# Keys and values two chunks ahead in a cross attention scan, with the biases moved

## What was changed

Keys and values of a chunk now have one of two sets of two PSUM banks (the value product uses the first bank of the set before the keys do). In the turn of chunk c, TensorE projects chunk c + 2, subtracts the high part of it, and subtracts the middle part of chunk c + 1. Loads and masking are one chunk further ahead. Bias and mask rows of four key blocks are one product of 504 columns, from a 128-row operand that GpSimd fills for each chunk; it was one product of 126 columns for each block. The column of valid flags of the values is written by GpSimd, and the bias of V is added after the division, where the transposed result is copied from PSUM. Half of the query stores are issued by ACT. The diff, cut (names of semaphores and tiles, and the preparation of the bias operand, are left out):

```diff
+                def kbank(s, b):
+                    return ps[:, KB0 + 2 * s + b, 0:4 * KC]
+                def vbank(s):
+                    return ps[0:KC, KB0 + 2 * s, 0:D]
...
-                    eng.dma_start(valid[:, s, :], a["valid"][bass.ds(off, KC), :].rearrange("k o -> o k")
-                                  ).then_inc(chunk_in[s], 16)
+                    eng.dma_start(valid[:, s, :], a["valid"][bass.ds(off, KC), :]).then_inc(chunk_in[s], 16)
+                def store_queries(eng, part, half):
+                    for n0 in range(len(Q_PARTS)):
+                        if Q_PARTS[n0] == part:
+                            r = ROWS * half + DK * n0
+                            eng.dma_start(q_dram[r:r + DK].rearrange("d p s -> (d p) s"),
+                                          qp[64 * half:64 * half + 64, part, :]).then_inc(q_written, 16)
...
                     def prepare(c, s, loads):
                         pool.wait_ge(chunk_in[s], loads)
                         pool.sem_inc(pool_passed, 1)
                         nc.gpsimd.tensor_scalar(unmasked[:, s, :], mask_b[:, s, :], 0.0, 0.0, ALU.is_equal,
                                                 ALU.is_equal).then_inc(unmasked_ready, 1)
-                        pool.wait_ge(unmasked_ready, c + 1)
+                        nc.gpsimd.tensor_scalar(row_mask[:, s, :], mask_b[:, s, :], 0.0, row_const[:, 2:3],
+                                                ALU.is_equal, ALU.is_le).then_inc(unmasked_ready, 1)
+                        pool.wait_ge(unmasked_ready, 2 * c + 1)
                         nc.gpsimd.tensor_tensor(ctx_m[:, s, :], ctx_in[:, s, :], unmasked[:, s, :], ALU.mult)
-                        nc.gpsimd.tensor_scalar(rows_m[0:5, s, :], unmasked[0:5, s, :], const[0:5, C_ROW4:C_ROW4 + 1],
-                                                None, ALU.max).then_inc(masked, 1)
+                        pool.wait_ge(unmasked_ready, 2 * c + 2)
+                        nc.gpsimd.tensor_tensor(rows_m[:, s, :, :],
+                                                row_mask[:, s, :].unsqueeze(1).broadcast_to([P, 4, KC]),
+                                                own_block[:, :].unsqueeze(2).broadcast_to([P, 4, KC]),
+                                                ALU.mult).then_inc(masked, 1)
+                    def ones(s):
+                        nc.gpsimd.tensor_copy(vv[:, s, :, DK:DK + 1],
+                                              valid[:, s, :].unsqueeze(1).broadcast_to([KC, H, 1])
+                                              ).then_inc(ones_ready, 1)
                     def keep(c, s):
...
                     _, m = counts(pool)
-                    prepare(0, 0, 48)
-                    prepare(1, 1, 48)
+                    for c in range(2):
+                        prepare(c, c, 48)
+                        ones(c)
+                    pool.wait_ge(k_in_psum, 2)
+                    prepare(2, 0, 96)
                     pool.wait_ge(k_ready, 2)
                     nc.gpsimd.tensor_copy(k_first[:, :, :].rearrange("p n k -> p (n k)"), k_out[:, 0, :]
                                           ).then_inc(copied, 1)
                     keep(0, 0)
                     def body(c, s):
-                        pool.wait_ge(k_in_psum, c * 2 + 2)
+                        pool.wait_ge(kv_written[s], (c - s) * 16 + 48)
                         pool.sem_inc(pool_passed, 1)
-                        prepare(c + 2, s, (c - s) * 24 + 96)
+                        pool.wait_ge(last_copied, c * 2 + 2)
+                        pool.sem_inc(pool_passed, 1)
+                        ones(s)
                         keep(c + 1, 1 - s)
+                        pool.wait_ge(k_in_psum, c * 2 + 4)
+                        pool.sem_inc(pool_passed, 1)
+                        prepare(c + 3, 1 - s, (c + s) * 24 + 96)
...
+                    sp.wait_ge(bias_cleared, 2)
+                    for i in range(4):
+                        r = slice(32 * i, 32 * i + 5)
+                        sp.dma_start(bias_in[r, :, :], a["bkx"][:, i:NP:4, :]).then_inc(bias_in_ready, 16)
+                        sp.dma_start(row_const[r, :], a["consts"][0:5, C_BA:C_ROW4 + 1]).then_inc(bias_in_ready, 16)
...
+                    sp.wait_ge(ones_ready, 1)
+                    sp.wait_ge(v_in_psum, 1)
+                    load_chunk(sp, 2, 0)
                     for part, ready in ((0, (q_high, 2)), (1, (q_mid, 2)), (2, (q_parts_ready, 2))):
                         sp.wait_ge(*ready)
-                        for half in range(2):
-                            for n0 in range(len(Q_PARTS)):
-                                if Q_PARTS[n0] == part:
-                                    r = ROWS * half + DK * n0
-                                    sp.dma_start(q_dram[r:r + DK].rearrange("d p s -> (d p) s"),
-                                                 qp[64 * half:64 * half + 64, part, :]).then_inc(q_written, 16)
+                        store_queries(sp, part, 0)
                     sp.wait_ge(q_written, 2 * (len(Q_PARTS) + 1) * 16)
                     sp.dma_start(q_all[:, :, 0:QB], q_dram[:, :, 0:QB]).then_inc(q_first_in, 16)
-                    sp.dma_start(q_all[:, :, QB:S], q_dram[:, :, QB:S]).then_inc(q_loaded, 16)
                     def store(c, s):
                         sp.wait_ge(k_ready, c * 2 + 2)
@@ -493,12 +520,17 @@
                     sp.wait_ge(v_ready, 1)
                     sp.dma_start(v_dram[0], vv[:, 0, :, :].rearrange("k h d -> k (h d)")).then_inc(kv_written[0], 16)
+                    sp.wait_ge(q_first_in, 16)
+                    sp.dma_start(q_all[:, :, QB:S], q_dram[:, :, QB:S]).then_inc(q_loaded, 16)
                     def body(c, s):
-                        sp.wait_ge(masked, c + 1)
+                        sp.wait_ge(masked, c + 2)
                         sp.sem_inc(sp_passed2, 1)
-                        sp.wait_ge(v_in_psum, c + 1)
+                        sp.wait_ge(ones_ready, c + 2)
                         sp.sem_inc(sp_passed2, 1)
-                        load_chunk(sp, c + 2, s)
+                        sp.wait_ge(v_in_psum, c + 2)
+                        sp.sem_inc(sp_passed2, 1)
+                        load_chunk(sp, c + 3, 1 - s)
                         store(c + 1, 1 - s)
...
-                    def split(c, s, free):
-                        for b in range(2):
-                            act.wait_ge(k_in_psum, c * 2 + (b + 1))
-                            act.sem_inc(act_passed, 1)
-                            nc.scalar.copy(k_high[:, b, :], kbank(b)).then_inc(high_ready, 1)
-                        for b in range(2):
-                            act.wait_ge(rest_in_psum, c * 2 + (b + 1))
-                            act.sem_inc(act_passed, 1)
-                            nc.scalar.copy(k_mid[:, b, :], kbank(b)).then_inc(mid_ready, 1)
+                    act.wait_ge(q_parts_ready, 2)
+                    for part in range(3):
+                        store_queries(act, part, 1)
+                    def high(c, s, b):
+                        act.wait_ge(k_in_psum, c * 2 + (b + 1))
+                        act.sem_inc(act_passed, 1)
+                        nc.scalar.copy(k_high[:, b, :], kbank(s, b)).then_inc(high_ready, 1)
+                    def mid(c, s, b):
+                        act.wait_ge(rest_in_psum, c * 2 + (b + 1))
+                        act.sem_inc(act_passed, 1)
+                        nc.scalar.copy(k_mid[:, b, :], kbank(s, b)).then_inc(mid_ready, 1)
+                    def low(c, s, b):
+                        act.wait_ge(low_in_psum, c * 2 + (b + 1))
+                        act.sem_inc(act_passed, 1)
+                        nc.scalar.copy(k_out[:, s, 4 * KC * b:4 * KC * b + 4 * KC], kbank(s, b)).then_inc(k_ready, 1)
+                    def take_v(c, s):
                         act.wait_ge(v_in_psum, c + 1)
                         act.sem_inc(act_passed, 1)
-                        free()
-                        nc.scalar.copy(vv[:, s, :, :].rearrange("k h d -> k (h d)"), ps[0:KC, VB, 0:H * (DK + 1)]
+                        act.wait_ge(ones_ready, c + 1)
+                        act.sem_inc(act_passed, 1)
+                        nc.scalar.copy(vv[:, s, :, 0:DK], vbank(s).rearrange("k (h d) -> k h d", d=DK)
                                        ).then_inc(v_ready, 1)
-                        for b in range(2):
-                            act.wait_ge(low_in_psum, c * 2 + (b + 1))
-                            act.sem_inc(act_passed, 1)
-                            nc.scalar.copy(k_out[:, s, 4 * KC * b:4 * KC * b + 4 * KC], kbank(b)).then_inc(k_ready, 1)
                     _, m = counts(act)
-                    split(0, 0, lambda: None)
+                    for c in range(2):
+                        take_v(c, c)
+                        for b in (1, 0):
+                            high(c, c, b)
+                        if c == 0:
+                            for step in (mid, low):
```

(165 more changed lines are left out.)

12 lines of the change are left out of this document (6 added, 6 removed).

## The computation

```python
# x: (1, 1024, 128), context: (1, 6404, 128), mask: (1, 1, 6404), 16 heads of 8
q = (layernorm(x) @ Wq.T + bq)          # per head
k = (context @ Wk.T + bk)
v = (context @ Wv.T + bv)
scores = q @ k.T / sqrt(8)
scores = where(mask == 0, -1e9, scores)
y = softmax(scores) @ v                 # then @ Wo.T + bo
x = x + tanh(g_xattn) * y
x = x + tanh(g_ffn) * transformer_block(layernorm(x))
```

## Where the time went without the edit

| what | us |
|---|---|
| time, median of 3 (794.18 to 797.48) | 794.25 |
| profiled execution, own time | 794.36 |
| its span | 792.5 |
| PE busy (share) | 642.6 (81%) |
| DVE busy (share) | 475.1 (60%) |
| ACT busy (share) | 390.1 (49%) |
| POOL busy (share) | 280.5 (35%) |
| first stage, 36 to 116 us: one reduction of a score group, DVE | 1.207 |
| there: one product of bias and valid flags for V, PE (16 passes, 4.0 us in all) | 0.332 |
| there: one masking product of the context, POOL | 0.450 |
| there: one mask row operation (5 partitions), POOL | 0.595 |
| there: one copy of values for keeping, POOL | 0.305 |
| there: ACT copies of keys, high, middle, last part, each | 0.578, 0.582, 0.592 |

### One profiled run, no edit

The page is one execution under the profiler, slowest core; times in us unless marked ns, Lnnn a source line. Parts: engine busy times, 40 slices in busy tenths (PEclk is TensorE's granted clock), DMA queues, the critical chain, the costliest instruction groups (busy, mean ns, idle before and its releaser), DMA issues. The chain is left out here.

```text
span 792.5 us, 16977 instructions
## 1 busy us (share of the span) xinstructions
PE 642.6 (81%) x5334; PEld 398.9 (50%) x5334; DVE 475.1 (60%) x765; ACT 390.1 (49%) x910; POOL 280.5 (35%) x278
## 2 busy tenths in 40 slices
PE   2588872699799889968663896999998768999995
PEld 1455551344344434422222574555555747888884
DVE  5255555488578768820008686777775346666665
ACT  1234340376477656756761113665555126666663
POOL 7422234600000000000002275554444019888883
PEclk9689895699799989977997898999999869999998
DMA  4721111832123132311212000000000026555530
GB/s 117 185 79 48 48 47 52 193 90 89 38 87 114 36 92 89 89 37 51 54 54 68 0 1 0 2 0 2 1 1 1 1 75 212 174 176 179 182 136 27
DMA packets 46881, 57.96 MB, mean 73 GB/s; under 512 B 12470, under 2 KB 40667, under 8 KB 46832
## 3 DMA queue, kind: packets, MB, share of 16 engines
q1 hardware_dynamic: 45136, 54.60, 23.3%
q0 software_dynamic: 1696, 2.74, 1.6%
HBM read 51.17 MB, written 6.06 MB: 72 GB/s over the span
## 5 line engine op out<-in xcount | busy, mean ns | idle before, releaser
L274 DVE TENSOR_REDUCE mx<-ps 128x8 f32<-128x1008 f32 x160 | 189.8, 1205 | 97.1 <-PE ps L257 96.7
L944 ACT ACTIVATE probs<-ps 126x512 f32<-126x512 f32 x320 | 171.8, 596 | 112.5 <-PE ps L852 110.8
L861 PE MATMUL ps<-probs,v_two 126*9 126x256 f32 x1152 | 94.3, 401 | 12.2 <-ACT probs L944 12.2
L852 PE MATMUL ps<-q_all,k_two 64*126 64x256 bf16 x576 | 90.2, 307 | 15.7 <-DMA v_two<-v_scratch 9.1
L1648 POOL TENSOR_TENSOR scaled<-silu,c_rows 128x512 f32<-128x512 f32 x64 | 82.7, 1293 | 35.3 <-DMA c_rows<-expert_weight_scratch 17.8
L1313 POOL TENSOR_TENSOR pn<-pw,recips 128x1024 f32<-128x1024 f32 x32 | 60.6, 1892 | 64.4 <-DVE recips L1342 64.4
L1288 ACT ACTIVATE pw<-ps,neg_m 128x256 f32<-128x256 f32 x128 | 58.9, 473 | 48.5 <-DVE neg_m L1328 48.5
L852 PEld LDWEIGHTS ps<-q_all,k_two 64*126 64x126 bf16 x576 | 46.6, 139 | 66.7 <-issue 32.8
L244 POOL DMA_DIRECT2D q_all<-neg_p x12 | 6.5, 545 | 197.8 <-DVE neg_p L304 197.8
L1611 ACT ACTIVATE silu<-ps 128x512 f32<-128x512 f32 x64 | 38.2, 599 | 50.9 <-PE ps L1375 46.9
L1667 DVE TENSOR_TENSOR ps<-scaled,ps 128x512 f32<-128x512 f32 x64 | 44.6, 696 | 30.9 <-POOL scaled L1648 30.9
(11 more groups left out here) (237 smaller groups left out, 1126.8 us busy)
## 6 DMA issues: line engine op xcount, KB each, us to landing
c_rows<-expert_weight_scratch SPq DMA_DIRECT2D x32, 512.0 KB, 4.0
k_two<-k_scratch SPq DMA_DIRECT2D x36, 252.0 KB
k_one<-k_scratch SPq DMA_DIRECT2D x27, 252.0 KB, 2.6
w_raw<-in_W_up SPq DMA_DIRECT2D x32, 128.0 KB, 3.0
v_two<-v_scratch SPq DMA_DIRECT2D x36, 70.9 KB
k_scratch<-k_out SPq DMA_DIRECT2D x10, 252.0 KB
w_raw<-in_W_down SPq DMA_DIRECT2D x32, 64.0 KB, 3.1
q_scratch<-qp SPq DMA_DIRECT2D x12, 128.0 KB, 2.4
```

What stands on the lines that cost most here:

```text
L274: nc.vector.tensor_reduce(mx[:, s, :, 2 * g:2 * g + 2, :].rearrange("p a n t -> p a (n t)"), ps[:, b:b + 2, 0:4 * KC].rearrange("p b (n k) ...
L852: last = nc.tensor.matmul(ps[0:KC, bank, QB * jj:QB * jj + QB], k_tile(r, 2 * g + jj), q_all[r, 2 * g + jj, q2:q2 + QB], start=True, stop= ...
L861: last = nc.tensor.matmul(ps[32 * j:32 * j + DK + 1, AC + g // 2, QB * (g % 2):QB * (g % 2) + QB], v_tile(head_of(g, j // 2, j % 2)), prob ...
L944: nc.scalar.activation(probs[:, g % 2, 2 * b:2 * b + 2, :].rearrange("k h q -> k (h q)"), ps[0:KC, s2_bank(stage, 2 * g + b), :], ACT.Exp) ...
```

## Measured

Slower: a run takes 2.3% more time than it did.

The changed kernel took 814.52 us (median of 4, 812.58 to 816.52) against 795.87 us before; the ratio is 1.0229, with a 95% interval of 1.018 to 1.0278. It is slower; whether by more than 2% stays open.

What follows compares the result with a forecast made beforehand. GpSimd's preparation behind the key copy was to bind: 38.5 + 8 x 9.1 + 6.4 = 117.7 against 120.5, 2.8 us less, plus 0.5 at the next stage's start, giving about 791 us, range 782 to 799.

Steps and rivals of the forecast that it cites:

- That GpSimd would bind, and through which chain: First stage, GpSimd: key copy, value copy, masks and products precede TensorE's next turn; 4.4 us, with waits 4.5.
- That the keys are complete 4.0 us into a turn at the higher clock and 5.2 at the lower: First stage: V, one bank, then three ACT copies complete the keys; with GpSimd's chain, a turn of 8.5 to 9.7 us.
- That TensorE would idle over 2 us per turn and fall to the lower clock: First stage: TensorE idle over 2 us per turn, lower clock expected as after an earlier 1.84 us idle; 9.1 us taken.
- a high and a low case: Turn length in the first stage: 8.5 to 9.7 us, with keys complete at the higher or lower clock; 9.1 taken.
- That the first turn begins 2 us later: Start of the first stage: about 2 us later, as half a second chunk comes before it; 38.5 in the sum.
- That the last scores come 6.4 us into the last turn: End of the first stage: the last scores wait only for the key copy, 6.4 us into the last turn.
- That the removed bias products, 2.0 us a turn, save time on TensorE: First stage, TensorE: eight bias products removed, 18.1 us over nine turns, 2.0 each, though partly under the weight loads.
- The rival of the forecast: GpSimd preparation costs 1 us more per turn and the clock stays low: 10.7 us a turn, about 804; slower 0.19.

## Looking back

### Why the prediction was wrong

The forecast was 791 us, faster; the measured time is 814.52 us, 2.3% slower.

The main cause: in the changed kernel TensorE begins a turn only when GpSimd has prepared the masks of a later chunk, GpSimd does that only after it has copied the keys just finished, and ScalarE finishes those keys late, as its copies wait for both banks. TensorE then stands idle for 3.37 us in each turn from the second on, and with that idle time the granted clock goes down, so the keys of the next turn are later still. Eight turns took 11.21 us each instead of 9.32, which is 15.1 of the 19.4 us by which the first stage ended later; a first score 5.1 us later, and a last turn 0.8 us shorter, make up the rest. Putting the preparation ahead of the key copy, and nothing else, brought the time to 792.62 us; letting ScalarE wait for one bank at a time, and nothing else, to 795.05 us; both together to 786.76 us.

Point by point:

- **That GpSimd would bind, and through which chain: right.** The forecast had TensorE's next turn wait for GpSimd's preparation behind the key copy, and put 4.5 us between complete keys and the next scores. The trace has 4.1 us in every turn. The 128x504 product took 1.03 us; its price of 1.29, from a 128x512 float32 product, was too high.
- **That the keys are complete 4.0 us into a turn at the higher clock and 5.2 at the lower: this is the step that failed.** They were complete after 5.2 us in the one turn at a granted clock of 0.96 and after 6.7 to 8.0 us in the others: 7.1 us on average over eight turns, where the forecast's 9.1 us a turn leaves 4.6. The forecast let each of ScalarE's copies follow its own bank. The wait counts in the diff say otherwise: the banks are taken in the order 1, 0, the counts are `b + 1`, and so the first copy waits for both. With the counts mended the keys were complete after 3.9 us in turns at a clock of 1.00, 4.7 to 5.4 us in turns at 0.81 or 0.82 and 5.8 us in the first, 4.7 us on average, close to the forecast's numbers; the kernel so mended took 795.05 us, inside the forecast's range of 782 to 799.
- **That TensorE would idle over 2 us per turn and fall to the lower clock: right in kind, too small in size.** The forecast took 9.1 us a turn, between a high and a low case, where 11.21 were measured. With 14 products per turn thrown into the wait, which do nothing but keep TensorE busy, the granted clock was 1.00 and a turn (mean of the second to the ninth) 9.37 us in place of 11.45; the stage ended 12.2 us earlier, and the time was 0.6% above the kernel before instead of 2.3%. The loss in the turns is therefore paid at the lower clock, but it is the wait that brought it; with the clock held up, the eight turns took 74.9 us, as many as before (74.6), and most of what was left is the later first score. The wait has its price at the higher clock too: 9.4 us a turn, against 8.0 to 8.5 us for turns of the kernel before at 0.99 or 1.00. The Trainium skill (TensorE: Matmul & The Clock Gate, Part 1: The HAM clock gate) says that the throttled state is the default and that activity releases it. The same page (HAM oscillation — how this bites in real kernels) tells of a loop with a wait in every iteration that starts each one at the lower clock. The trace agrees: in seven of the eight turns that began after 3.37 us idle the first eight score products took 0.56 to 0.60 us; in the eighth they took 0.40, as at the higher clock.
- **That the first turn begins 2 us later: it was 5.1.** The forecast counted half a second chunk. The load of the queries was also issued later (34.47 against 31.63 us), as the query stores ahead of it now follow the load of the third chunk. With ScalarE's counts mended TensorE had done its work on the first chunks at 36.4 us, and its first scores waited until 39.74 us for the queries: that load alone holds the start back by 3.3 us of the 5.1. In the changed kernel the work on the first chunks ended later still. How much of the other 1.8 us is ScalarE's order and how much the clock stays open: with that order kept and only the preparation moved, the first scores came at 39.46 us, at a granted clock of 0.84 from 30 to 35 us where the changed kernel had 0.50.
- **That the last scores come 6.4 us into the last turn: it was 8.7.** The keys were late there too, 7.2 us into the turn. The forecast's sum put the last scores at 117.7 us, and they came at 139.94, 22.2 us later: 16.9 us of that are the eight turns, 3.0 the start and 2.3 the last turn.
- **That the removed bias products, 2.0 us a turn, save time on TensorE: half of it, and without effect.** The wide products that replace them take 1.0 us; TensorE's busy time in a turn at the higher clock fell from 6.29 to 5.31 us, while it waited for GpSimd.
- **The rival of the forecast, 10.7 us a turn from dearer GpSimd operations and a low clock, gave 804 us.** The direction and the low clock were there, and 11.21 us a turn lies above even this; the dearer operations were not. It was ScalarE's order that was late.

That the extra work on GpSimd is the cause by its amount alone is excluded: with all of it kept, and only moved ahead of the key copy, the kernel took 792.62 us. Leaving out the two mask row operations of each turn gave 791.65 us; with 1.56 us less wait per turn, turns at a granted clock of 1.00 came back too. The gains of the single mendings can't be added: each of them shortens the same chain, and together they gave 27.8 us, not the sum of 21.9 and 19.5.

### What to carry to other kernels

When work is moved a stage ahead, look at what its producer does just before it in its own queue: the preparation for two chunks ahead stood behind a copy that needs the chunk at hand, so running ahead bought nothing until one of the two orders was changed. Read wait counts against the order in which the counter is raised; two loops over the same banks in the same order still lose a bank's time if one of them counts from the wrong end. A wait that TensorE spends idle in every turn must be priced with the clock that follows it, and the price checked by keeping TensorE busy through it.

### What the runs showed of the hardware

Work that nobody reads made the kernel faster: 14 products of 504 columns per turn, 3.1 us, took the turn of the changed kernel from 11.45 to 9.37 us, as the granted clock rose to 1.00 from between 0.64 and 0.84. Shorter equal waits did not give equal turns: without the mask row operations each turn began after 1.81 us idle, yet turns of 7.79 us at a granted clock of 1.00 alternated with turns of 9.35 us at 0.82. A GpSimd product of 128x504 with both inputs broadcast and a bfloat16 result took 1.03 us, a plain float32 one of 128x512 in the same kernel 1.30 us.
